# Attention and FFN layer on eight cores: value products of the last fourteen key slots in twos, the maxima of x spread together, one signal for each row-maximum unit

**Profile.** One profiled execution on the slowest core, in us unless ns is written; L12 is line 12 of the kernel. 1 busy time (PEld: TensorE's weight loads), 2 busy tenths in 40 slices (PEclk: granted clock), 3 DMA queues, 4 the chain that ended last, 5 costly groups with the idle time before them and its releaser, 6 DMA issues.

```text
span 191.0 us, 4000 instructions; the slowest of 8 cores (189.5 to 191.0 us)
## 1 busy us (share of the span) xinstructions
PE 172.6 (90%) x1518; PEld 80.7 (42%) x1518; DVE 142.0 (74%) x224; ACT 106.9 (56%) x224; POOL 81.4 (43%) x144
## 2 busy tenths in 40 slices
PE   7699889997999989898998999999999999998970
PEld 2253255454432332352224242323243454777850
DVE  3347278688999999989999969586691067795772
ACT  3007621328687484925769676988778555245430
POOL 7600071431553531206591126454816523279741
PEclk9999999999999999999999999999999999999998
DMA  4950346754261003002910000000000001000111
GB/s 95 256 198 0 105 142 167 301 158 156 82 168 61 3 0 112 3 0 36 178 38 0 5 0 2 5 0 0 1 3 1 3 0 55 3 0 2 58 55 55
DMA packets 8254, 11.98 MB, mean 63 GB/s; under 512 B 812, under 2 KB 5676, under 8 KB 8108
## 3 DMA queue, kind: packets, MB, share of 16 engines
q1 hardware_dynamic: 7804, 10.55, 17.8%
q0 software_dynamic: 432, 1.18, 3.6%
HBM read 8.65 MB, written 4.19 MB: 67 GB/s over the span
## 4 chain that ended last, share of the span: by engine, by line
PE 60%; DVE 20%; issue 5%; POOL 5%; DMA 4%; ACT 4%; DVEq 0%; POOLq 0%; SPq 0%; ACTq 0%
PE ps L1423 14%; DVE row_max L1085 12%; PE ps L1280 8%; PE ps L1355 6%; PE ps L1478 6%; PE ps L1403 6%; DMA x_t<-in_x_t 4%; PE ps L1523 4%; ACT probs L929 3%; PE ps L1442 3%; PE ps L1396 3%; DVE row_max L1081 3%; POOL all_parts L821 3%; PE ps L1361 3%; PE ps L1327 2%
## 5 line engine op out<-in xcount | busy, mean ns | idle before, releaser
L1085 DVE TENSOR_REDUCE row_max<-ps 128x2 f32<-128x1024 f32 (+1 forms) x64 | 71.3, 1150 | 11.9 <-PE ps L1361 6.5
L929 ACT ACTIVATE probs<-ps 128x512 f32<-128x512 f32 (+1 forms) x104 | 51.6, 571 | 15.6 <-PE ps L1403 15.1
L1423 PE MATMUL ps<-probs,v_ones 128*32 128x512 f32 (+3 forms) x432 | 41.8, 462 | 0.4 <-DVE o_turned L1103 0.2
L1355 PE MATMUL ps<-stack 64*128 64x512 f16 (+3 forms) x192 | 33.9, 328 | 3.1 <-DVE row_max L1085 1.4
L925 ACT ACTIVATE probs<-ps 128x512 f32<-128x512 f32 (+1 forms) x56 | 26.5, 526 | 14.1 <-PE ps L1396 13.9
L757 POOL TENSOR_SCALAR_AFFINE_SELECT probs<-probs 128x512 f32<-128x512 f32 x32 | 20.4, 640 | 31.3 <-ACT probs L929 25.4
L1403 PE MATMUL ps<-stack 64*128 64x512 f16 (+1 forms) x104 | 26.3, 368 | 3.3 <-ACT probs L929 2.6
L1355 PEld LDWEIGHTS ps<-stack 64*128 64x128 f16 x192 | 9.8, 93 | 20.4 <-DVE row_max L1085 9.4
L1361 PE MATMUL ps<-above_parts,ident_parts 64*128 64x128 bf16 x256 | 17.7, 216 | 0.0
L1081 DVE TENSOR_REDUCE row_max<-ps 128x4 f32<-128x1024 f32 (+1 forms) x16 | 15.1, 951 | 3.0 <-PE ps L1361 2.8
L1280 PE MATMUL ps<-x_t,wqkv 128*128 128x512 f32 x32 | 15.7, 608 | 1.6 <-DMA x_t<-in_x_t 1.4
(11 more groups left out here) (132 smaller groups left out, 256.9 us busy)
## 6 DMA issues: line engine op xcount, KB each, us to landing
stack<-qk_rows SPq DMA_DIRECT2D x12, 256.0 KB, 3.4
qk_rows<-all_parts SPq DMA_DIRECT2D x9, 256.0 KB
x_rows<-in_x_rows SPq DMA_DIRECT2D x1, 1024.0 KB, 8.0
out_x<-x_t SPq DMA_DIRECT2D x4, 256.0 KB, 2.5
qk_rows<-spare_rows SPq DMA_DIRECT2D x3, 256.0 KB
wqkv<-in_w_qkv SPq DMA_DIRECT2D x1, 512.0 KB, 6.3
x_t<-in_x_t SPq DMA_DIRECT2D x1, 512.0 KB, 7.4
x_t<-in_x_t SPq DMA_DIRECT2D x2, 256.0 KB, 7.6
```

The source lines that it names most:

```text
L929: act.activation(tile[:, j, 0:w], ps[:, 4 + use % BANKS, 0:w], ACT.Exp, scale=scale_of_exp).then_inc(exp_done, 1)
L1085: dve.tensor_reduce(maxima[:, half, :, p, column], banks[:, :, 0:w], AX.X, ALU.max).then_inc(free_of(step), 2)
L1355: last_of_bank.append(pe.matmul(ps[:, pair_bank(step, i), c0:c0 + w], stack[g][rows, c, Q, p, tile_cols(qt % TILES)], stack[g][rows, half, ...
L1423: last = pe.matmul(ps[32 * j:32 * j + 32, O_BANK, c0:c0 + w * P], v_ones[:, kt, g * HG + j, :], probs[slot_count[n, s] % RING][:, j, 0:w * ...
```

**Timings so far.**

- measured time, median of 3: 193.03 us
- span of the profiled execution, slowest core: 191.0 us
- TensorE matmul busy: 172.6 us (90%)
- VectorE busy: 142.0 us (74%)
- ScalarE busy: 106.9 us (56%)
- GpSimd busy: 81.4 us (43%)
- share of TensorE in the chain that ended last: 60%
- share of VectorE in that chain: 20%
- granted TensorE clock, mean of the cores: 0.991 to 0.997

**Task.**

```python
def reference(x, W_qkv, W_proj, w_gate, w_up, w_down):      # x: (8, 1024, 256) float32
    q, k, v = split(x @ W_qkv.T)                            # 16 heads of 16 channels
    scores = einsum('bhqd,bhkd->bhqk', q, k) / sqrt(16)
    scores = where(tril(ones), scores, -inf)                # causal
    out = einsum('bhqk,bhkd->bhqd', softmax(scores), v)
    x = layernorm(x + out @ W_proj.T)                       # no weight or bias
    h = silu(x @ (w_gate / 127).T) * (x @ (w_up / 127).T)   # 768 hidden channels, integer weights
    return layernorm(x + h @ (w_down / 127).T)
```

**Patch.** Values of slot 40 to 53 are placed by a list of lags: an even slot three slots behind its scores, an odd one two behind, so that slots 40 and 41 come together behind the scores of 43, and so on; the last four come behind the last scores. `PAIRED` is now a set of slots, the same ones as before. The spread of the three maxima of x stands behind the first half of the first key product. The signals of bank pairs go by a count for each use: one for a max unit and for a step that uses one bank, two for others.

```diff
-PV_LAG = 2
-PAIRED = {0, 3, 4}
+LAGS = [2] * 40 + [3, 2] * 7
+PAIRED = {0, 1, 2, 3} | set(range(12, 24))
...
+def releases(key):
+
+    return 1 if key[0] == "max" or single(key) else 2
...
-                steps += scores(k) + (values(k - PV_LAG) if k >= PV_LAG else [])
-        place(steps + [step for k in range(len(flat) - PV_LAG, len(flat)) for step in values(k)] * (n == rounds - 1),
-              (n, n + 1))
+                steps += scores(k) + [step for j in range(len(flat)) if min(j + LAGS[j], len(flat) - 1) == k
+                                      for step in values(j)]
+        place(steps, (n, n + 1))
...
-    for first in [step for step in order if step[0] == "st" and step[1] in PAIRED and step[3] in (0, 2)]:
+    for first in [step for step in order if step[0] == "st" and flat.index(step[1:3]) in PAIRED and step[3] in (0, 2)]:
...
+    released, early_releases = {}, 0
+    for pair in range(3):
+        count = 0
+        for key in sorted((key for key in pair_of if pair_of[key][0] == pair), key=lambda key: pair_of[key][1]):
+            released[key] = count
+            count += releases(key)
+            if pair == 2 and pair_of[key][1] < early_pairs:
+                early_releases = count
...
         def wait_ready(engine, step, b):
-            pair, before = pair_of[key_of(step)]
-            engine.wait_ge(pair_ready[pair], 2 * before + (2 if single(step) else b + 1))
+            key = key_of(step)
+            engine.wait_ge(pair_ready[pair_of[key][0]], released[key] + (b + 1 if releases(key) == 2 else 1))
...
                 if kind == "l1":
-                    last.then_inc(free_of(step), 2)
+                    last.then_inc(free_of(step), 1)
...
                     dve.tensor_reduce(maxima[:, half, :, p, column], banks[:, :, 0:w], AX.X,
-                                      ALU.max).then_inc(free_of(step), 2)
+                                      ALU.max).then_inc(free_of(step), 1)
...
                     if (c, m, b, kc) == (0, 0, 1, 1):
-                        pe.wait_ge(maxima_done, 2)
-                        spread_maxima([X_MAX.start])
+                        pe.wait_ge(maxima_done, 4)
+                        spread_maxima(range(X_MAX.start, X_MAX.stop)).then_inc(maxima_step, 1)
                     last = pe.matmul(ps[:, pair_bank(step, b), :], wqkv[:, kc, cols], x_t[c][:, kc, :],
                                      start=kc == 0, stop=kc == KC - 1)
                 last.then_inc(ready_of(step), 1)
-                if (c, m, b) == (0, 0, 1):
-                    pe.wait_ge(maxima_done, 4)
-                    spread_maxima(range(X_MAX.start + 1, X_MAX.stop)).then_inc(maxima_step, 1)
...
                     if (p, c0) == todo[-1]:
-                        for last in last_of_bank:
-                            last.then_inc(ready_of(step), 1)
+                        last_of_bank[1].then_inc(ready_of(step), 1)
```

More of the change, by code:

```diff
@@ L571, in pair_bank @@
             return 2 * pair_of[key_of(step)][0] + b * (not single(step))
-        def uses(step):
-            return 2 if single(step) else 1
         def wait_ready(engine, step, b):
-            pair, before = pair_of[key_of(step)]
-            engine.wait_ge(pair_ready[pair], 2 * before + (2 if single(step) else b + 1))
+            key = key_of(step)
+            engine.wait_ge(pair_ready[pair_of[key][0]], released[key] + (b + 1 if releases(key) == 2 else 1))
         def wait_read(engine, step, b=1):
-            pair, before = pair_of[key_of(step)]
-            engine.wait_ge(pair_free[pair], 2 * before + (2 if single(step) else b + 1))
+            key = key_of(step)
+            engine.wait_ge(pair_free[pair_of[key][0]], released[key] + (b + 1 if releases(key) == 2 else 1))
         def wait_free(engine, step):
-            pair, before = pair_of[key_of(step)]
+            key = key_of(step)
+            pair, before = pair_of[key]
             if before:
-                engine.wait_ge(pair_free[pair], 2 * before)
+                engine.wait_ge(pair_free[pair], released[key])
             if pair == 2 and before == early_pairs:
@@ L1082, in row_maxima @@
                                       banks.rearrange("r i (p k) -> r i p k", p=2)[:, :, :, 0:w],
-                                      AX.X, ALU.max).then_inc(free_of(step), 2)
+                                      AX.X, ALU.max).then_inc(free_of(step), 1)
                 else:
                     dve.tensor_reduce(maxima[:, half, :, p, column], banks[:, :, 0:w], AX.X,
-                                      ALU.max).then_inc(free_of(step), 2)
+                                      ALU.max).then_inc(free_of(step), 1)
                 if n >= NG and step[2] == len(max_units[n]) - 1:
@@ L1148, in add_projection @@
                                   two_tiles(x_rows[:, c * TILES:(c + 1) * TILES, :], b), ALU.add
-                                  ).then_inc(free_of(step), uses(step))
+                                  ).then_inc(free_of(step), 1)
                 wait_read(dve, step, b)
@@ L1156, in x1_low @@
                 dve.tensor_tensor(half_of(x1_lo[c], b), by_channels(step, b), half_of(x1_hi[c], b),
-                                  ALU.subtract).then_inc(free_of(step), uses(step))
+                                  ALU.subtract).then_inc(free_of(step), 1)
             def open_gated(k):
@@ L1218, in add_ffn @@
                                          scalar=FFN_SCALE, in1=two_tiles(x1[c], b), op0=ALU.mult,
-                                         op1=ALU.add).then_inc(free_of(step), uses(step))
+                                         op1=ALU.add).then_inc(free_of(step), 1)
                 wait_read(dve, step, b)
@@ L1364, in scores_for_max @@
                     if (p, c0) == todo[-1]:
-                        for last in last_of_bank:
-                            last.then_inc(ready_of(step), 1)
+                        last_of_bank[1].then_inc(ready_of(step), 1)
             def wait_for_banks(step):
                 if bank_use[step] == 0:
-                    pe.wait_ge(pair_free[2], 2 * early_pairs)
+                    pe.wait_ge(pair_free[2], early_releases)
                 room = bank_use[step] + banks_of(step) - BANKS
@@ L1445, in project @@
                 if kc == KC - 1:
-                    last.then_inc(ready_of(step), uses(step))
+                    last.then_inc(ready_of(step), 1)
             def turn_x1(c, b):
```

**Predicted.** TensorE was taken to set the pace where value products are regrouped, from 142 to 166 us. With 2.8 us added and 0.4 to 0.8 saved, about 2.1 us net, the forecast was 195.1 us, range 193.4 to 196.2.

**Effect.** The edit cost 1.0% of the run time.

The changed kernel takes 195.07 us (median of 4 runs, 194.65 to 195.45), the kernel before 193.08 us on the same chip: 1.0102 times as long, with an interval of 1.0088 to 1.0115. It is slower by 2.0 us.

The account below looks back on a forecast made before the run.

Parts of the forecast that it names:

- A second score step waits for a PSUM bank: Slots 46/47 to 52/53: second score step waits until ScalarE reads the first's first bank; about 0.65 us idle each, 2.6 us.
- The size of that wait: Between paired score steps: starts about 1.0 us apart, 0.33 us covered by work; 2.6 us at four places, 0.2 at 44/45.
- The saving of values in twos: TensorE's value products: three new joints at slots 40/41, 44/45, 46/47, each saving about 0.13 us, about 0.4 us.
- The earlier spread of the maxima: At the start: maxima spread about 0.85 us earlier, but TensorE has 3.6 us of projections without a wait; counted as nothing.
- One signal in place of two: Signals of bank pairs: one in place of two removes no row of work; saves nothing to 0.3 us.
- The forecast's strongest way to a faster kernel: Earlier tables, less row-maximum signal time, better overlap of score steps with ScalarE: joints win, 192.3 us; chance of faster 0.12.
- The rival explanation: Follow-up's rival: later, bunched value products themselves cost the time; with down steps moved it stays 195.1 us; no chance given.

**Why the time was forecast well, and three of its terms were not.**

The change makes the kernel 2.0 us slower (195.07 against 193.08 us). The main cause is that putting the value products of the last fourteen key slots in twos also puts their score steps in twos, and TensorE then has to wait for ScalarE between the two. With the values alone put back two slots behind their scores the kernel took 191.9 us, 3.2 us less than the changed one, and in rounds 7 and 8, where the change costs 3.10 us, it was back at 22.31 us.

- **A second score step waits for a PSUM bank.** Each score step of at most 256 columns takes two of three banks, so the second of two in a row waits until ScalarE has read the first one's first bank. This was forecast, for the right slots, and is shown: TensorE stood idle 0.69 us at four places and 0.31 us at a fifth. With a down-projection step moved to between the two at those four places, the values unmoved, the kernel took 193.01 us, 2.1 us less, and the distance between the two score steps stayed at 1.08 us. Perfetto Trace Analysis in the Trainium skill (Matmuls) says that independent matmul groups should rotate through different banks, so that the reading of one overlaps the next group; the trace agrees, with 0.69 us where three banks leave no room for a second step of two.
- **The size of that wait was taken too small.** The forecast had 1.0 us between the starts and 0.65 us lost at each of four places, 0.2 us "or a little more" at the fifth, 2.8 us in all. The trace has 1.08 us between the starts, 0.75 us at each of four places (1.08 less the 0.33 us of a score step) and 0.38 us at the fifth (0.92 us from the down step to the scores in place of 0.54): 4 x 0.75 + 0.38 = 3.38 us. The forecast added 0.43 us, from the start of the scores to ScalarE's start, and 0.55 us for one half of the exponentials, taken as half of a row of two. The chain of waits has 0.60 us for the half that the bank waits for, and 0.04 us from its end to the second score step; the forecast left out both differences.
- **The saving of values in twos was taken too large.** Three new joints (two value products back to back) were forecast, about 0.4 us. Two were worth 0.14 and 0.13 us (two products of 256 columns 1.00 us in place of 1.14, one of 256 and one of 128 columns 0.79 in place of 0.92). The third, the first pair in order of time, gave 0.01 us or less: behind the first of its products there had stood the transposition of the row maxima, and that product held TensorE 0.45 us there, not 0.57. So 3.38 - 0.27 = 3.11 us, and 3.10 us was measured.
- **The earlier spread of the maxima counts nothing.** This was forecast, since TensorE had no wait for the scale, and is shown: the spread alone took 193.14 us against 193.12 us.
- **One signal in place of two was forecast at nothing to 0.3 us, and it is worth 1.2 us.** This is the step that failed. The prediction looked for rows of work that go away, and none does; what went was time between rows. TensorE's side comes out at the upper end of the forecast: alone it gave 0.31 us (192.78 against 193.09 us). VectorE's side, an increment by one in place of two, alone gave 0.94 us (192.15 us). With it 77 waits that had stood as instructions of their own in VectorE's queue are gone (122 before, 45 after): each reduction now carries its wait itself. The first row maximum starts 0.34 us after the start of its unit's last matmuls in place of 0.42, and the 0.04 to 0.11 us around the row maxima go, which stand on the chain of waits again and again from 24 to 130 us. The two gains lie where the chain runs through them: with VectorE's side alone the stretch up to the first value product is 0.3 us shorter, the one up to round 7 is 0.6 us shorter, and rounds 7 and 8 are as before.
- **The total came out right by luck, because the misses cancel.** The forecast was about 2.1 us net: 2.8 added, 0.4 to 0.8 saved (its own terms, 0.4 us of joints and 0 to 0.3 us of signals, make 0.4 to 0.7). The runs have 3.1 us lost in rounds 7 and 8, where the forecast had 2.8 - 0.4 = 2.4, and 1.2 us gained before them, where it had 0 to 0.3. That is 1.9 us net, and 2.0 us was measured.
- **The forecast's strongest way to a faster kernel** had three parts. The earlier scale brought nothing, the row-maximum units lost more signal time than "a little", and the score steps did not overlap ScalarE better than thought but worse (1.08 us between the starts in place of 1.0).
- **The rival explanation**, that values further behind their scores and more of them behind the last scores cost the time, is not borne out: they stood there unmoved in the kernel of 193.01 us.
- **What was left there:** with the four down-projection steps moved, rounds 7 and 8 still took 23.44 us in place of 22.31. The timeline has 4 x 0.21 us (1.08 less 0.33 and 0.54), the 0.38 us of the fifth place and the 0.27 us saved, which makes 0.95 of the 1.13 us. The rest stands where one of the moved steps had been ahead of a product of the attention projection: that down-projection step took 0.45 us there and 0.54 between the scores, and the product that now follows a score step took 1.06 us in place of 0.96. That is 0.19 us, so the sum is 1.14, and nothing is left to put down to the rival.

**What to carry to other kernels.**

Putting two steps of one kind together puts their neighbours together too. Before grouping, ask how many buffers two neighbours in a row take and how long the reader holds one: here a joint saved 0.14 us and each pair of score steps cost 0.75 us. On an engine that sets the pace, look also at the "issue" pieces between its rows and at the waits that stand in its queue as instructions of their own, as they can be the cost of how a step signals and not of its work.

**What the runs showed of the hardware.**

- In these kernels a VectorE instruction that signals by two has its wait in front of it as an instruction of its own, and one that signals by one carries its wait itself. With the signal by two none of the 80 row-maximum reductions carries a wait, and the wait for TensorE's scores stands 78 times in the queue; with the signal by one all 80 carry it, and it stands there 3 times. Such an instruction shows 0.02 us in the profile, and the hand-over to the first row maximum is 0.42 us with it and 0.34 us without. Over the kernel the difference was 0.94 us. The profiles of all four kernels with the signal by two (before, spread alone, TensorE's side alone by one and by two) have 4,000 instructions, and those of all four without it have 3,923. Whether the price comes from the separate wait alone or in part from the larger increment was not tested apart. The Trainium skill's main page, Trainium Kernel Development and Optimization (Key Constraints), has compute semaphores go by one; the signals by two ran here, at this price.
- On TensorE one signal by two was no dearer than one by one: the kernel took 0.9985 of the time before with the first (192.85 against 193.12 us) and 0.9983 with the second (192.78 against 193.09 us). There the waits stand on the weight loads and the signals on the matmuls, and the signal by two added no instruction (4,000 with and without it). TensorE: Matmul & The Clock Gate in the Trainium skill (Why this matters for your kernels) gives about 26 ns for each increment behind matmuls that run together, and one signal on the last as the cheaper form. The runs agree in direction and about in size: the first row maximum starts 0.40 us after the start of its unit's last matmuls in place of 0.42 when only this signal changes, and the whole is 0.27 to 0.31 us.
- An earlier end of the first engine's work need not move anything: with the maxima spread together the scale came 0.86 us sooner, and the time stayed within 0.1% of what it was (193.14 against 193.12 us).
